# The first attention's softmax sums taken once a head and widened by TensorE, with a new order of the work on four engines

**Trace summary.** One profiled execution on the slowest core, in us unless ns is written; L12 is line 12 of the kernel. 1 busy time (PEld: TensorE's weight loads), 2 busy tenths in 40 slices (PEclk: granted clock), 3 DMA queues, 4 the chain that ended last, 5 costly groups with the idle time before them and its releaser, 6 DMA issues.

```text
span 513.4 us, 11692 instructions
## 1 busy us (share of the span) xinstructions
PE 417.0 (81%) x3515; PEld 293.3 (57%) x3515; DVE 371.7 (72%) x1975; ACT 337.4 (66%) x798; POOL 272.1 (53%) x436
## 2 busy tenths in 40 slices
PE   2995388869898989998998899899989986676345
PEld 1784257437765775677666756675657554534224
DVE  3222044998799888988898889888979799597700
ACT  1262264737878688868895979687968785467333
POOL 5403011654577457755675467547754585557612
PEclk9997789979999999999999999999999999799678
DMA  8300000101010101010101010101010001100000
GB/s 212 121 1 22 11 18 1 36 21 28 12 25 21 37 5 32 23 37 2 34 23 38 2 33 23 37 3 33 23 37 13 2 24 30 31 1 10 11 1 12
DMA packets 21417, 13.97 MB, mean 27 GB/s; under 512 B 6228, under 2 KB 20874, under 8 KB 21354
## 3 DMA queue, kind: packets, MB, share of 16 engines
q1 hardware_dynamic: 18754, 9.81, 7.5%
q0 software_dynamic: 592, 2.03, 1.2%
q10 hardware_dynamic: 2008, 1.38, 1.0%
HBM read 6.06 MB, written 1.05 MB: 14 GB/s over the span
## 4 chain that ended last, share of the span: by engine, by line
PE 38%; DVE 20%; ACT 16%; issue 14%; POOL 11%; POOLq 0%; ACTq 0%; DVEq 0%
PE ps L1209 30%; PE ps L1212 7%; DVE Sb L661 4%; DVE top L651 4%; DVE S L654 4%; POOL E_ L467 4%; ACT hT L919 3%; DVE top L657 3%; POOL E_ L486 2%; DVE st L640 2%; ACT L919 1%; ACT E_ L905 1%; POOL ln L440 1%; POOL u L460 1%; ACT y1T L889 1%
## 5 line engine op out<-in xcount | busy, mean ns | idle before, releaser
L486 POOL TENSOR_TENSOR E_<-E_,Sb 128x480 f32<-128x480 f32 x64 | 77.0, 1204 | 76.5 <-ACT E_ L905 61.3
L467 POOL TENSOR_TENSOR E_<-S,top 128x480 f32<-128x480 f32 x64 | 63.7, 995 | 25.1 <-DVE top L651 24.9
L651 DVE MAX8 top<-S 128x8 f32<-128x120 f32 x256 | 52.8, 268 | 19.5 <-ACT S L948 19.5
L661 DVE MATCH_REPLACE8 Sb<-top,S 128x120 f32<-128x120 f32 x256 | 65.5, 267 | 0.0
L654 DVE MATCH_REPLACE8 S<-top,S 128x120 f32<-128x120 f32 x256 | 65.5, 267 | 0.0
L1209 PE MATMUL ps<-kbdc,qcT 128*128 128x480 f32 x128 | 59.3, 572 | 2.4 <-ACT qcT L1051 2.2
L905 ACT ACTIVATE E_<-E_ 128x480 f32<-128x480 f32 x64 | 38.4, 600 | 26.4 <-POOL E_ L467 26.4
L657 DVE MAX8 top<-S 128x8 f32<-128x120 f32 x256 | 53.0, 269 | 0.0
L1209 PE MATMUL ps<-kbd,q1T 128*64 128x512 f32 x128 | 37.5, 698 | 11.9 <-issue 11.9
L1212 PE MATMUL ps<-ident,E_ 128*120 128x128 f32 (+1 forms) x262 | 40.9, 289 | 5.9 <-ACT pcT L900 5.2
L1212 PEld LDWEIGHTS ps<-ident,E_ 128*120 128x120 f32 (+1 forms) x262 | 33.6, 147 | 16.0 <-ACT pcT L900 7.6
(11 more groups left out here) (211 smaller groups left out, 1002.1 us busy)
## 6 DMA issues: line engine op xcount, KB each, us to landing
kbd<-k1T SPq DMA_DIRECT2D x128, 8.0 KB
kbdc<-kcT SPq DMA_DIRECT2D x128, 7.5 KB
ew<-in_L_xcond_e_w ACTq DMA_DIRECT2D x1, 1152.0 KB
xM<-xA SPq DMA_DIRECT2D x8, 128.0 KB, 2.1
xB<-xM SPq DMA_DIRECT2D x8, 128.0 KB, 2.1
c<-in_ctx SPq DMA_DIRECT2D x8, 120.0 KB, 2.2
vcM<-vcA SPq DMA_DIRECT2D x8, 120.0 KB, 2.6
vcB<-vcM SPq DMA_DIRECT2D x8, 120.0 KB, 2.5
```

Of the source, the lines that this page charges most:

```text
L467: g.tensor_tensor(E_[:, b, h:h + 4, :], S[:, b, h:h + 4, :], top[:, b, h:h + 4, 0:1].to_broadcast([L, 4, LC]), ALU.subtract) \
L486: g.tensor_tensor(E_[:, b, h:h + 4, :], E_[:, b, h:h + 4, :], Sb[:, b, h:h + 4, :], ALU.mult) \
L651: v.max(top[:, b, h, 0:8], S[:, b, h, :]).then_inc(max1_ok, 1)
L661: v.match_replace(Sb[:, b, h, :], top[:, b, h, 8:16], S1[:, h % 4, :], GONE).then_inc(rep2_ok, 1)
```

**Timings so far.**

| what | value |
|---|---|
| median of 3 runs | 515.32 us (513.24 to 516.32) |
| the profiled execution | 515.21 us, its span 513.4 us |
| TensorE matmul (PE) busy | 417.0 us, 81% |
| TensorE weight load (PEld) busy | 293.3 us, 57% |
| VectorE (DVE) busy | 371.7 us, 72% |
| ScalarE (ACT) busy | 337.4 us, 66% |
| GpSimd (POOL) busy | 272.1 us, 53% |
| mean granted TensorE clock | 0.95 of full speed |
| chain that ended last | PE 38%, DVE 20%, ACT 16%, issue 14%, POOL 11% |

**Reference program.**

```python
# layer 0: mixture of three experts
nx = layer_norm(x);  q, k, v = nx @ Wq, ctx @ Wk, ctx @ Wv           # ctx: 120 rows a sequence
evidence = softmax(q @ k.T / sqrt(128)) @ v
probs = softmax(concat(nx, evidence, cond) @ router_W + router_b)    # 3 experts
routed = sum_e probs[e] * (silu(concat(nx, evidence, cond) @ e_w1[e] + e_b1[e]) @ e_w2[e] + e_b2[e])
x = x + sigmoid(silu(... @ gate_w1) @ gate_w2 + gate_b2) * (routed @ out_w + out_b)
# layer 1: 16 heads of 8 channels; shift, scale and gate come from cond
h = ln(x) * (1 + sc_msa) + sh_msa
q, k, v = h @ w_qkv + b_qkv, rolled by 32 tokens, cut into windows of 64
o = softmax(q @ k.T / sqrt(8)) @ v        # per window and head: the "first softmax" of layer 1
x = x + g_msa * (o @ w_so + b_so)
h = ln(x) * (1 + sc_mca) + sh_mca
s = (h @ w_q + b_q) @ keys(ctx).T / sqrt(8)                          # 120 keys
x = x + g_mca * (softmax over the 16 largest s, times values(ctx), @ w_co + b_co)
h = ln(x) * (1 + sc_mlp) + sh_mlp
x = x + g_mlp * (silu(h @ w_m1[:, :512]) * (h @ w_m1[:, 512:]) @ w_m2 + b_m2)
```

**Patch.** The matrix of ones now gives one sum a head: four blocks of 32 partitions (sequence x window), 16 heads in each, 64 tokens wide, in bank 3. VectorE takes the reciprocal of this 128 x 64 tile. TensorE widens it to 128 channels x 256 tokens with four matmuls against a fixed 0/1 matrix (`wide1`, made once by GpSimd). ScalarE copies the unnormalised output to SBUF (`o1u`), and VectorE multiplies the two. The number of matmuls for values and sums stays 64 a pair.

The lists of four engines are reordered. GpSimd normalises the probabilities of layer 0 (`prototypes_norm`) at the end of the iteration that makes them, ahead of two products for the top 16, and its products `keep_top` move behind some of its subtractions `shift`. VectorE does the sum of the cross softmax one iteration boundary later and its window work before the third block of `top16`. ScalarE takes two exponentials of the cross softmax (`exps`) out from before the experts' activations and before the last block's activations. TensorE moves the product with w_so ahead of the gate and the first cross values behind the turning of z2. Three buffers are written in place (`P0`, `t0`). TensorE also gets dummy matmuls (`keep_busy`) at five places where it waits: 22 before the first window scores, 14, 14 and 6 in the first iterations, and 9 in the last.

```diff
 P0 = sb("P0", L, 2, LC)
-P0n = sb("P0n", L, 2, LC)
 P0T = sb("P0T", LC, 2, L)
...
 zb = sb("zb", L, 2, C)
-t0, t2, dl = sb("t0", L, 2, C), sb("t2", L, 2, C), sb("dl", L, 2, C)
+t0 = sb("t0", L, 2, C)
 x1 = sb("x1", L, 2, C)
...
 d1 = sb("d1", L, 2, NH, WIN)
-ones1 = sb("ones1", 128, 2, 32)
-r1 = sb("r1", C, 2, L)
+ones1 = sb("ones1", 128, NH // 2, 32)
+wide1 = sb("wide1", 128, 4, C)
+r1 = sb("r1", 128, WIN)
+o1u = sb("o1u", C, 2, L)
 x1w = sb("x1w", L, 2, C)
...
             pool.dma_start(dst, src).then_inc(w_far, 16)
+    def widening():
+        g.memset(wide1[:, :, :], 0.0).then_inc(half_ok, 1)
+        pool.wait_ge(half_ok, 3)
+        for n in range(4):
+            w = wide1[:, n, :].rearrange("p (h d) -> p h d", d=D)
+            g.affine_select(out=w, in_=w, compare_op=ALU.not_equal, fill=1.0, base=-32 * n,
+                            pattern=[[-1, NH], [0, D]], channel_multiplier=1).then_inc(half_ok, 1)
     def zeros():
...
         pool.wait_ge(r0_ok, after(i, 1))
-        g.tensor_tensor(P0n[:, :, :], P0[:, :, :], r0[:, :, None].to_broadcast([L, 2, LC]), ALU.mult) \
+        g.tensor_tensor(P0[:, :, :], P0[:, :, :], r0[:, :, None].to_broadcast([L, 2, LC]), ALU.mult) \
             .then_inc(P0n_ok, 1)
...
         i1, i2, i3 = i - 1, i - 2, i - 3
-        if 1 in live:
-            prototypes_norm(i1)
         if 2 in live:
...
             keep_top(i3, 1, 0)
-            widen(i3, 0)
         if 1 in live:
...
             keep_top(i3, 1, 1)
+            widen(i3, 0)
             shift(i3, 1, 2)
-            keep_top(i3, 1, 2)
+        if 2 in live:
+            pool.wait_ge(pe_z2, after(i2 - 1, 1))
+            normalise(mv2_ok, ln2_ok, z2_ok, xA, mv2, ln2, z2, EPS1, i2)
+        if 3 in live:
             shift(i3, 1, 3)
             shift_top(i3, 1)
-        if 2 in live:
-            pool.wait_ge(pe_z2, after(i2 - 1, 1))
-            normalise(mv2_ok, ln2_ok, z2_ok, xA, mv2, ln2, z2, EPS1, i2)
-        if 3 in live:
+            keep_top(i3, 1, 2)
             keep_top(i3, 1, 3)
...
             shift(i2, 0, 2)
-            keep_top(i2, 0, 2)
-            shift(i2, 0, 3)
         if 3 in live:
...
         if 2 in live:
+            shift(i2, 0, 3)
             shift_top(i2, 0)
...
             swiglu(i3, 3)
-        if 2 in live:
+        if 0 in live:
+            prototypes_norm(i)
+        if 2 in live:
+            keep_top(i2, 0, 2)
             keep_top(i2, 0, 3)
...
     for h in range(2):
-        r = v.memset(diagonal(ones1, 64 * h, 64, D * h, [[32 + 2 * D, 2], [1, D]]), 1.0)
+        r = v.memset(diagonal(ones1, 64 * h, 64, h, [[34, NH // 2], [NH, 2]]), 1.0)
     r.then_inc(zero_ok, 1)
...
         dve.wait_ge(t1_ok, after(i, 2, b + 1))
-        add(2, t0, t2).then_inc(t2_ok, 1)
+        add(2, t0, t0).then_inc(t2_ok, 1)
     def residual(i):
...
         dve.wait_ge(pe_thT, after(i, 1))
-        v.scalar_tensor_tensor(dl[:, :, :], two(bank(1, L, 0, TP)), 1.0, t2[:, :, :], ALU.add, ALU.mult) \
+        v.scalar_tensor_tensor(t0[:, :, :], two(bank(1, L, 0, TP)), 1.0, t0[:, :, :], ALU.add, ALU.mult) \
             .then_inc(dl_ok, 1)
...
         dve.wait_ge(x1w_ok, after(i - 1, 1))
-        v.tensor_tensor(x1[:, :, :], dl[:, :, :], x0[:, :, :], ALU.add).then_inc(x1_ok, 1)
+        v.tensor_tensor(x1[:, :, :], t0[:, :, :], x0[:, :, :], ALU.add).then_inc(x1_ok, 1)
     def prototypes_max(i):
...
                         .to_broadcast([L, 8, WIN]), ALU.subtract).then_inc(d1_ok, 1)
+    def window_sums(w):
+        dve.wait_ge(pe_o1, after(w, 1))
+        v.reciprocal(r1[:, :], bank(3, 128, TP, TP + WIN)).then_inc(r1_ok, 1)
     def window_norm(w):
-        dve.wait_ge(pe_o1, after(w, 1))
-        v.reciprocal(r1[:, :, :], two(bank(5, C, TP, 2 * TP))).then_inc(r1_ok, 1)
-        dve.wait_ge(r1_ok, after(w, 1))
-        v.tensor_tensor(o1T[:, :, :], two(bank(5, C, 0, TP)), r1[:, :, :], ALU.mult).then_inc(o1T_ok, 1)
+        dve.wait_ge(pe_r1, after(w, 1))
+        dve.wait_ge(o1u_ok, after(w, 1))
+        v.tensor_tensor(o1T[:, :, :], two(bank(3, C, TP, 2 * TP)), o1u[:, :, :], ALU.mult).then_inc(o1T_ok, 1)
     def cross_values(j):
...
             router_max(i1)
+        if 3 in live:
+            softmax_sum(i3, 0)
+            cross_values(i3)
+        if 2 in live:
+            window_sums(i2)
         if 1 in live:
...
                 modulations()
+        if 2 in live:
+            window_norm(i2)
         if 3 in live:
...
         if 2 in live:
-            window_norm(i2)
+            x_after_window(i2)
+            stats(xA_ok, st2_ok, mv2_ok, xA, st2, mv2, i2)
         if 3 in live:
             top16(i3, 1, 3)
-        if 2 in live:
-            x_after_window(i2)
-        if 3 in live:
-            cross_values(i3)
-        if 2 in live:
-            stats(xA_ok, st2_ok, mv2_ok, xA, st2, mv2, i2)
+        if 1 in live:
+            experts(i1, 0)
         if 3 in live:
...
         if 1 in live:
-            experts(i1, 0)
-        if 1 in live:
             experts(i1, 1)
-        if 1 in live:
             residual(i1)
...
                 conditions()
-        if 2 in live:
-            softmax_sum(i2, 0)
         if 1 in live:
...
             .then_inc(p1T_ok, 1)
+    def o1_copy(w):
+        act.wait_ge(pe_o1, after(w, 1))
+        a.copy(o1u[:, :, :], two(bank(5, C, 0, TP))).then_inc(o1u_ok, 1)
     def z_copy(i, b):
...
         act.wait_ge(nm0_ok, after(i, 1))
+        act.wait_ge(pe_P0T, after(i - 1, 1))
         for b in range(2):
...
             p1T_copy(i2, 2)
+        if 2 in live:
+            p1T_copy(i2, 3)
         if 1 in live:
...
             pcT_copy(i3, 0)
-        if 2 in live:
-            p1T_copy(i2, 3)
         if 3 in live:
...
                 conditions()
-        if 3 in live:
-            exps(i3, 1, 2)
         if 1 in live:
...
                 fold()
+        if 2 in live:
+            o1_copy(i2)
+        if 1 in live:
             act.wait_ge(pe_e1, after(i1, 1))
...
             gate_tanh(i1)
+        if 1 in live:
+            z_copy(i1, 0)
+        if 3 in live:
+            pcT_copy(i3, 3)
+        if 1 in live:
+            z_copy(i1, 1)
         if 3 in live:
             exps_top(i3, 1)
-        if 1 in live:
-            z_copy(i1, 0)
-        if 3 in live:
-            pcT_copy(i3, 3)
-        if 1 in live:
-            z_copy(i1, 1)
-        if 3 in live:
-            exps(i3, 1, 3)
-            oc_copy(i3, 0)
+            exps(i3, 1, 2)
         if 2 in live:
...
             queries_copy(i2)
+        if 3 in live:
+            exps(i3, 1, 3)
+            oc_copy(i3, 0)
         if 3 in live:
...
             cross_values(i1)
-        if 2 in live:
-            exps(i2, 0, 2)
         if 3 in live:
...
         if 2 in live:
+            exps(i2, 0, 2)
             exps(i2, 0, 3)
...
+    def keep_busy(n, count):
+        for _ in range(count):
+            mm(bank(n, 128, 0, 128), ident[:, :], ident[:, :])
...
         pe.wait_ge(q1T_ok, after(w, 1))
-        pe.wait_ge(kbd1_in, after(w, 16 * NH))
         b, q = t // 2, t % 2
...
             pe.wait_ge(vcA_ok, after(w, 1))
+            if w == 0:
+                keep_busy(3, 22)
+            pe.wait_ge(kbd1_in, after(w, 16 * NH))
         elif t == 1:
...
         pe.wait_ge(p1T_ok, after(w, 4))
-        for off in (0, TP):
+        for b in range(2):
+            for h in range(2):
+                for q in range(2):
+                    for gq in range(NG):
+                        o = 512 * 5 + L * b + WIN * h
+                        mm(ps[32 * gq:32 * gq + 32, o:o + WIN], vbd1[:, (2 * b + h) * NG + gq, q, :],
+                           p1T[:, b, 2 * gq + q, WIN * h:WIN * h + WIN], q == 0, q == 1)
+        for n in range(NH // 2):
             for b in range(2):
                 for h in range(2):
-                    for q in range(2):
-                        for gq in range(NG):
-                            o = 512 * 5 + off + L * b + WIN * h
-                            lhsT = ones1[:, q, :] if off else vbd1[:, (2 * b + h) * NG + gq, q, :]
-                            r = mm(ps[32 * gq:32 * gq + 32, o:o + WIN], lhsT,
-                                   p1T[:, b, 2 * gq + q, WIN * h:WIN * h + WIN], q == 0, q == 1)
+                    part, o = 32 * (2 * b + h), 512 * 3 + TP
+                    r = mm(ps[part:part + 32, o:o + WIN], ones1[:, n, :],
+                           p1T[:, b, n, WIN * h:WIN * h + WIN], n == 0, n == NH // 2 - 1)
         r.then_inc(pe_o1, 1)
+    def window_widen(w):
+        if w == 0:
+            pe.wait_ge(half_ok, 7)
+        pe.wait_ge(r1_ok, after(w, 1))
+        for n in range(4):
+            r = mm(bank(3, C, TP + WIN * n, TP + WIN * n + WIN), wide1[:, n, :], r1[:, :])
+        r.then_inc(pe_r1, 1)
     def swiglu_in(c):
...
         for b in range(2):
-            r = back_to(half(1, b, LC), P0n[:, b, :])
+            r = back_to(half(1, b, LC), P0[:, b, :])
         r.then_inc(pe_P0T, 1)
...
             expert_in(1).then_inc(pe_e1, 1)
```

(48 more changed lines are left out.)

**Outcome.** Change in run time: +1.3%.

The changed kernel took 518.81 us (median of 7 runs, 516.86 to 524.29). The kernel before took 513.24 us beside it (median of 7, 511.39 to 516.32). The ratio is 1.013, with a 95% interval from 1.011 to 1.016: slower by 1.3%. The profiled execution took 518.81 us, its span 516.7 us. Ratios here leave disturbed runs out and medians do not, so the two can differ a little.

A forecast was written before the change was run, and what follows sets the result against it. Time was held to be set by TensorE's work, nearest to saturation, plus waits between the four engines' fixed lists. 515 - 12 (iterations) - 4 (dummies at the ends) = 499 us, put at 501, range 491 to 511.

The forecast's parts named there:

- most of 14 us: Whole kernel: 515 us before, less 12 us from the iterations and 4 us at the ends, put at 501 us.
- Step that failed first: Window-attention sums: reciprocal falls from 1.74 to about 0.45 us; four small matmuls, a copy and a round trip are added.
- the strongest one to the other side: VectorE waits for widened sums, later top 16 blocks come late, each iteration grows about 1 us: 520 us; slower 0.07.
- Second step: Full iterations: of 5.6 us of removed waits and work, 2 us an iteration counted on the path.
- Third step: Start and last block, TensorE cold: dummy matmuls fill waits ahead of both and bring back about 4 us altogether.
- 12 us from the iterations: Middle of the span: 2 us an iteration over six to seven iterations gives about 12 us.
- 4 us at the ends: First window scores and last block: dummy matmuls bring back about 4 us altogether.
- a saving of 1.3 us a pair in the sums: VectorE's reciprocal in the window sums: from 1.74 us to about 0.45 us with a quarter of the columns.

**Why the prediction was wrong.**

**The main cause is the new way to take the sums.** The forecast was 501 us; the kernel got slower, 518.8 against 513.2 us (ratio 1.013). With the old sums put back into the changed kernel it took 509.9 us (ratio 0.994, 0.991 to 0.997), and the new sums alone in the old kernel took 524.5 us (ratio 1.023, 1.019 to 1.027). So the sums cost about 2% either way, some 9 to 11 us, and all the rest together gains 0.6%, some 3 us. Both parts were forecast wrong: the sums as a small gain, the rest as most of 14 us.

**Step that failed first: the widening counted as a small item inside a gain.** The forecast listed the reciprocal's fall from 1.74 us as a saving and gave the four added matmuls no price of their own. The reciprocal did fall, to 0.56 us (forecast 0.45), which frees VectorE of 1.2 us a pair. But the four matmuls take 1.00 us of TensorE (0.83 us until the next product starts), in a stretch where it runs without a wait, and it was the engine nearest to its limit, 46 of 50 us busy. VectorE's freed time is given back on the spot: it then waits 1.75 us for the widened result. With the old sums, and four matmuls of that size which nobody waits for, the kernel took 518.0 us (ratio 1.005) against 509.9 without them. By the ratios TensorE's added work is thus 1.1 of the 1.95% that the sums cost, by the medians nearly all of it. The rest is the round trip to VectorE and back, and was not measured by itself.

How the added work becomes time differs with the order. In the old kernel with the new sums alone a full iteration grew by 1.0 us, at full clock: TensorE works 48.7 instead of 47.9 us in it and waits 4.2 instead of 4.1. The longest of these waits that could have taken the work in, 0.9 us for the experts' activations, did not, because they came 1.0 us later as well: the third block of top 16 starts that much later behind the small reciprocal, and the activations hang on it. This is the way that the prediction had named as the strongest one to the other side (VectorE waits for the sums, its later blocks come late, each iteration grows by 1 us, 520 us); it gave all of "slower" a chance of 0.07. In the changed kernel the iterations did not grow so, and that its 518.8 us lie near that 520 is chance. There an iteration at full clock took 51.3 us, against 51.1 with the old sums, and the two in which the clock fell took 52.1 and 52.9 us, where those of the old sums with such a fall took 51.0 to 51.4. By these single traces the added work costs most where the clock falls; why, no run shows.

The by-form groups of the changed kernel from 150 to 410 us (five pairs; busy us and mean ns of one, then idle time before, with what ended it; TensorE's matmuls are L1229) show both prices, and the one of the next point:

```profile
L1229 PE MATMUL ps<-r,wide 128*128 128x64 f32 x40 | 5.0, 268 | 0.0
L756 DVE TENSOR_TENSOR o1T<-ps,o1u 128x256 f32<-128x256 f32 x5 | 2.1, 424 | 8.7 <-PE ps L1229 8.7
L1229 PE MATMUL ps<-h2T,wq 128*128 128x256 f32 x10 | 3.7, 460 | 8.3 <-ACT h2T L897 8.3
```

Five us of work on TensorE, 8.7 us of waiting on VectorE; and 8.3 us of waiting for h2T, which were 2.0 us before.

**Second step: 2 us an iteration on the path, out of 5.6 us of removed waits and work.** Both waits did go (1.56 us of TensorE for the normalised probabilities, 2.72 us of ScalarE at an exponential). In a full iteration at full clock (from ScalarE's copy of k1T at 196.9 us) TensorE begins the experts' second product 3.2 us nearer to the start of the iteration than before. At the product with w_q the lead is 2.3 us and at the first cross scores 1.2 us. In the next iteration, where the clock fell, it was 2.8, 2.0 and 0.1 us. What took it is first the reordering itself: ScalarE now has the table load and two exponentials (288.04 to 290.2 us) between the turning of z2 and h2T, where TensorE then stands 1.66 us. The kernel before had its table load under the experts' second product and waited there 0.39 us. Behind it comes a wait of 0.88 us for ScalarE's copy of the cross output, which now stands behind h2T; the kernel before waited only 0.22 us between w_q and the scores, for the queries. Earlier in the iteration there is a new limit too: TensorE waits 0.2 to 0.6 us in four of the five full iterations for the transfers of k1T into `kbd`, which keep SyncE's queue busy for 11.7 us; in none of its full iterations did the kernel before wait for them. On the table load, the Trainium skill ("ScalarE: Activation LUTs", section "What ACT_TABLE_LOAD costs") gives about 1283 ns for every set, and the trace agrees: 1.28 us. The drain of some 1380 ns that the section adds to it is not seen here: the load began as the copy before it ended, and the next activation 1.29 us after the load. The gain left over was 0.8 us in an undisturbed iteration (51.3 against 52.1 us), and 1.0 us with the old sums, not 2; and there are five full iterations, not six to seven.

**What the prediction did not think of: the waits cost clock.** Windows of the changed kernel around that wait (length; busy us of TensorE's matmuls and weight loads, VectorE, ScalarE and GpSimd, with counts; granted clock, third from the end; DMA share; GB/s):

```profile
284.40:287.80 3.40, 3.40 (x33) 3.40 (x32) 3.37 (x25) 1.25 (x5) 2.63 (x6) 1.00 0.02 5
287.80:291.20 3.40, 1.75 (x38) 1.22 (x37) 2.77 (x11) 3.11 (x6) 1.75 (x3) 1.00 0.00 0
291.20:294.60 3.40, 2.94 (x11) 2.24 (x12) 1.82 (x7) 1.71 (x4) 1.69 (x3) 0.50 0.17 49
294.60:298.00 3.40, 3.40 (x16) 1.91 (x15) 1.89 (x13) 2.22 (x4) 3.12 (x8) 0.99 0.22 62
```

In the second row TensorE is busy for 1.75 of 3.40 us, and the third runs at half clock (1.2 instead of 2.4 GHz): two matmuls with w_q take 1.06 us instead of 0.67. The Trainium skill ("TensorE: Matmul & The Clock Gate", section "HAM oscillation — how this bites in real kernels") describes a kernel that waits in each step and therefore begins each next step cold; the trace agrees in kind, but not in its regularity: this wait stands in all five full iterations, and the clock fell behind it in two. Between 146 and 400 us the kernel before has no stretch below full clock and neither has the old kernel with the new sums alone; the changed kernel has two such places, with the old order in the last iterations one, without its dummies three, with the old sums three, with the free-running matmuls four. So these drops belong to the new order. In the changed kernel the two iterations with a drop took 0.9 and 1.6 us more than the shortest at full clock (51.3 us); with the old sums they took 51.0, 51.0 and 51.4 us, against 51.1. The spread of its runs follows the clock (516.9 us at 0.943, 524.1 and 524.3 at 0.927 and 0.928). How much of the lost gain is theirs was not measured by itself.

**Third step: 4 us from the dummies.** They did what was said of them where they stand: in the last block sixteen matmuls took 5.87 us without them and, in two groups of eight at 1.97 us, 4.1 us behind them. Yet without them the kernel took 520.8 us (ratio 1.016, 1.010 to 1.021), which can't be told from 1.013. At the start, ScalarE's first copy of k1T came at 45.5 us in the changed kernel and at 48.5 us without the dummies. But in two variants whose programs are the changed kernel's up to there it came at 42.9 and 45.7 us, at a granted clock of 1.00 and 0.93: 2.8 us between two runs of the same program. The same holds for the kernel with the old sums, which was there at 42.6 us.

In the changed kernel the part from the last such copy to the end grew from 106.4 to 111.8 us. Its timeline there shows ScalarE at the top values and TensorE behind it, and a pause with no cause in the profile:

```profile
433.94 0.32 PE L1229 MATMUL ps<-p1T,ones 128*32 128x64 f32 x7 [2.58 <-issue]
...
445.91 0.42 ACT L923 ACTIVATE tops<-tops 128x256 f32<-128x256 f32 x1 [3.71 <-POOL tops L489]
...
488.41 0.42 ACT L923 ACTIVATE tops<-tops 128x256 f32<-128x256 f32 x1 [6.46 <-POOL tops L489]
...
490.13 2.89 PE L1232 MATMUL ps<-ident,E_ 128*120 128x128 f32 x12 [5.04 <-ACT ocu L928]
```

That the order makes these waits longer is not shown. The kernel before waits 6.7 us at the second place too, in three pieces (1.73 and 2.26 us for exponentials, 2.73 us for the top values), and TensorE 5.01 and 3.08 us. With the old order in the last two iterations alone the part took 108.1 us in the profiled run, with waits for the top values of 5.08 and 4.25 us, and the median of ten runs was 520.0 us (ratio 1.005, 1.000 to 1.009). With the changed order, old sums and free-running matmuls it took 108.8 us. The four traces with the changed order at the end took 108.8 to 111.8 us there, and the old order with the new sums alone 109.4. So the end got 2 to 5 us longer with either part of the change, and what of it belongs to which stays open.

The arithmetic of the forecast in measured terms: instead of 12 us from the iterations, some 0.8 us in each undisturbed one, less where the clock fell; instead of 4 us at the ends, 2.4 us won by the first copy of k1T and 5.4 us lost behind the last; and in place of a saving of 1.3 us a pair in the sums, a cost of 9 to 11 us in all.

**What to carry to other kernels.**

Moving work from a less busy engine to the one that is nearest to its limit must be priced at its full time on that engine, small matmuls too: four of 64 columns with 128 x 128 weights were 1.00 us, nearly what the other engine saved. Less is right only where a wait of that engine is shown to take it in, and where what it waits for does not come later too. After a wait is taken away, follow the same iteration to its next two or three waits before counting the gain, and look at what now stands directly ahead of the instruction that the busiest engine waits for, a table load above all. A wait of one or two us on TensorE can cost twice, as the clock may fall behind it: here it did in two of five iterations. And a landmark that comes 3 us earlier in one trace proves nothing until two traces of the same program have been laid side by side.

**What the runs showed of the hardware.**

A float32 matmul of 64 columns costs nearly as much as one of 128 columns where the weights are 128 x 128. The timeline of the changed kernel lists the widening's four matmuls as 8, and the experts' second product as 12, with 128 columns each:

```profile
284.43 1.50 PE L1229 MATMUL ps<-ew2o,hT 128*128 128x128 f32 x12
```

That is 0.125 us for each listed one, as the widening's 1.00 us for 8; from the start of one group to the start of the next it is 0.112 and 0.104 us. The weight loads seem to set the pace; the by-form row of the changed kernel has 0.13 us for each of them:

```profile
L1229 PEld LDWEIGHTS ps<-r,wide 128*128 128x128 f32 x40 | 5.3, 192 | 0.3
```

VectorE's reciprocal of 128 x 256 took 1.74 us and of 128 x 64 0.56 us, while a plain product of 128 x 256 took 0.42 us. By an estimate from these two sizes it costs 0.17 us and 6.1 ns a column; the forecast's 0.45 us for the small one left out the fixed part.

In the run of small matmuls against ones there are pauses for which the profile names no cause. The changed kernel has one of 2.58 us at 433.94; timeline of the old kernel with the new sums alone:

```profile
441.71 0.83 PE L1233 MATMUL ps<-p1T,ones 128*32 128x64 f32 x23 [2.42 <-issue]
```

The kernel before has one of 1.32 us (at 76.69) and the changed kernel with the old sums two of 1.42 and 1.18 us, so the pauses come with either kind of sums; those over 1.5 us came with the new ones only, in three of five traces. They were not looked into further.
